# Attention and NF4 feed-forward kernel: first loads on two queues, a reordered opening with split products for the low-rank term, and four reorderings at the end

### What does this kernel compute?

```python
def _L0_xattn_ref(hidden_states, key_value_states, attention_mask, position_bias, ln_weight, w_q, w_k, w_v, w_out):
    x = _rmsnorm(hidden_states, ln_weight)
    h_q, h_k, h_v = x @ w_q.T, key_value_states @ w_k.T, key_value_states @ w_v.T   # (b, 128, 32, 128)
    score = jnp.einsum('bqhd,bkhd->bhqk', h_q, h_k) + position_bias[None]
    score = softmax of score where the mask allows, 0 elsewhere
    attn = jnp.einsum('bhqk,bkhd->bqhd', score, h_v).reshape(b, lq, H * DH)
    return hidden_states + attn @ w_out.T

def _L0_ffn_ref(x, w_codes, absmax, W_a, W_b):
    W = (NF4_CODE[w_codes].reshape(out_f, blocks, -1) * absmax[:, :, None]).reshape(out_f, in_f)
    return jnp.einsum('bsi,oi->bso', x, W) + SCALE * (x @ W_a @ W_b)

x = x + _L0_xattn_ref(_layernorm(x), ctx_4096, mask, ...)
x = x + _L0_ffn_ref(_layernorm(x), ...)
```

### What was edited?

In the opening, ScalarE issues the loads of the first keys' weights in two halves, and SyncE begins with the two halves of the first context block and the other blocks; halves are split into parts as they land. Ten more identity products come first. The low-rank factors are loaded later, three times each, at partitions 0, 32 and 64 of a tile cleared by VectorE, so that one fp32r product over 96 rows sums the three part products; all four such products follow the first keys and go to other banks. The first keys are opened and closed by finer waits, and the first values wait for the weights' halves one at a time, each of the first three also for a copy of a low-rank product. At the end, ScalarE copies the last head's first half of queries ahead of the second half of the attention output; VectorE makes the low part of the second feed-forward tile one tile earlier; and the last tile's product, addition and store are done in two halves of 256 columns.

```diff
--- before.py
+++ after.py
@@ -60,11 +60,12 @@
 SPLITS = 8
-EARLY_LORA = 3
 TURN_BEFORE = (5, 7)
 FFN_TRANSPOSE_BEFORE = 5
-WARM_UP = 4
+WARM_UP = 14
+STACKED = 3
+STACK = 32
 f32 = mybir.dt.float32
 f32r = mybir.dt.float32r
@@ -169,7 +170,9 @@
         ctx_sum = [ctx_raw[BLOCK_D], flat(wv_raw[:, 0:2, :]), ctx_raw[BLOCK_C], flat(wv_raw[:, 2:4, :])]
         lora_stage = [flat(k_raw[:, :, :])[:, i * D:(i + 1) * D] for i in range(2)] + [v[:, b, :] for b in (6, 7)]
         lora_stage = [t.rearrange("p (a b) -> p a b", a=2) for t in lora_stage]
-        wa, wb = (v[0:R, i, :] for i in range(2))
+        wa, wb = (v[0:STACKED * STACK, i, :] for i in range(2))
+        wa_parts, wb_parts = (xn_hi[0:STACKED * STACK, i, 0:D] for i in range(2))
+        wa_low, wb_low = slice(2 * STACK, 3 * STACK), slice(STACK, 2 * STACK)
         x_stage = [wv_raw[:, i, :] for i in range(4)] + two_tiles(flat_blocks(pT[:, :, :, :])) + [v[:, b, :] for b in (4, 5)]
         ffn_stage = [kT[:, i, f * D:(f + 1) * D] for i in range(2) for f in range(2)]
         mask_raw = codes[:, :].bitcast(u8).rearrange("p (b k) -> p b k", b=B)
@@ -223,13 +226,20 @@
                       [s_flat(0), w_ps[0][:, :], w_ps[1][:, :], w_ps[2][:, :]]]
         first_queries = [s_flat(1), w_ps[0][:, :]]
         next_queries = [w_ps[1][:, :], w_ps[2][:, :]]
-        lora_banks = [s_flat(1), s_flat(0), o_ps[0][:, :], o_ps[1][:, :]]
+        lora_banks = [o_ps[0][:, :], o_ps[1][:, :], o_ps[2][:, :], s_flat(1)]
         ctx_loaded = [sem(f"ctx_loaded{i}") for i in range(4)]
         x_loaded = [sem(f"x_loaded{i}") for i in range(2)]
         mask_loaded = sem("mask_loaded")
         lnw_loaded = sem("lnw_loaded")
         lora_loaded = sem("lora_loaded")
...
         lora_stored = sem("lora_stored")
         q_loaded = sem("q_loaded")
         k_loaded = sem("k_loaded")
@@ -342,11 +352,16 @@
                         sp.dma_start(pT[Q * k:Q * (k + 1), i, :, :],
                                      p_blocks[Q * i:Q * (i + 1), k, :, :]).then_inc(pT_loaded, 16)
-            sp.dma_start(wa, wa_d).then_inc(lora_loaded, 16)
-            sp.dma_start(wb, wb_d).then_inc(lora_loaded, 16)
-            load_k(0)
-            for block_at in range(4):
+            sp.dma_start(ctx_raw[0][:, 0:HT], ctx_d[0, :, 0:HT]).then_inc(ctx_first_loaded, 16)
+            sp.dma_start(ctx_raw[0][:, HT:T], ctx_d[0, :, HT:T]).then_inc(ctx_loaded[0], 16)
+            for block_at in range(1, 4):
                 sp.dma_start(ctx_raw[block_at], ctx_d[block_at]).then_inc(ctx_loaded[block_at], 16)
+            sp.wait_ge(lora_cleared, 2)
+            for i in range(STACKED):
+                sp.dma_start(wa[STACK * i:STACK * i + R, :], wa_d).then_inc(lora_loaded, 16)
+                sp.dma_start(wb[STACK * i:STACK * i + R, :], wb_d).then_inc(lora_loaded, 16)
             for hf in range(2):
                 sp.dma_start(resid[:, hf * HB:(hf + 1) * HB, :],
                              x_d[hf * HB:(hf + 1) * HB].rearrange("b t d -> t b d")).then_inc(x_loaded[hf], 16)
@@ -430,10 +445,14 @@
                 group(g, False)
             group(GROUPS - 1, True)
-            for b in range(B):
+            for b in range(B - 1):
                 sp.wait_ge(out_added, B * PAIRS + b + 1)
                 sp.dma_start(out_d[b], resid[:, b, :]).then_inc(stored, 16)
-            sp.wait_ge(stored, 16 * B)
+            for i in range(2):
+                at = slice(i * (D // 2), (i + 1) * (D // 2))
+                sp.wait_ge(out_added, B * PAIRS + B + i)
+                sp.dma_start(out_d[B - 1, :, at], resid[:, B - 1, at]).then_inc(stored, 16)
+            sp.wait_ge(stored, 16 * (B + 1))
         @block.gpsimd
         def _(pool):
@@ -723,25 +742,36 @@
                     copy(xn_hi[:, c, half(hf)], turn_banks[hf][c], scale=lnw[:, c:c + 1]).then_inc(xn_hi_done, 1)
+            act.dma_start(k_raw[:, 0:2, :], k_d[0, :, 0:2, :]).then_inc(k_first_loaded, 16)
+            act.dma_start(k_raw[:, 2:4, :], k_d[0, :, 2:4, :]).then_inc(k_loaded, 16)
             act.wait_ge(const_done, 2)
             copy(rms_b[:, 0:1], minus_half[:, 0:1])
+            act.wait_ge(k_first_loaded, 16)
+            copy(first_hi[:, 0:2, :], k_raw[:, 0:2, :]).then_inc(k_hi_done, 1)
+            act.wait_ge(ctx_first_loaded, 16)
+            copy(block_hi[0][:, 0, :], ctx_raw[0][:, 0:HT]).then_inc(ctx_first_hi, 1)
+            act.wait_ge(ctx_loaded[0], 16)
+            copy(block_hi[0][:, 1, :], ctx_raw[0][:, HT:T]).then_inc(ctx_hi_done, 1)
             act.wait_ge(k_loaded, 16)
-            copy(first_hi, k_raw[:, :, :]).then_inc(k_hi_done, PRODUCTS)
-            for n in range(4):
+            copy(first_hi[:, 2:4, :], k_raw[:, 2:4, :]).then_inc(k_hi_done, PRODUCTS - 1)
+            for n in range(1, 4):
                 split_first(n, block_hi[n], ctx_raw[n])
-            act.wait_ge(k_lo_done, PRODUCTS)
-            for c in range(EARLY_LORA):
-                lora_copy(c)
             copy_first_keys(0, 1, 0)
+            copy_first_keys(1, 0, 0)
+            act.wait_ge(lora_loaded, 32 * STACKED)
+            copy(wa_parts, wa).then_inc(lora_hi_done, 1)
+            copy(wb_parts, wb).then_inc(lora_hi_done, 1)
+            copy_first_keys(2, 1, 1)
             for half_at in range(2):
                 split_first_values(half_at)
-            copy_first_keys(1, 0, 0)
-            copy_first_keys(2, 1, 1)
+            act.wait_ge(k_lo_done, PRODUCTS)
+            for c in range(C):
+                lora_copy(c)
+            copy_first_keys(3, 0, 1)
             split_q(0)
-            copy_first_keys(3, 0, 1)
-            for c in range(EARLY_LORA, C):
-                lora_copy(c)
             stage_x(0)
             copy_first_values(0)
             copy_first_values(1)
@@ -818,8 +848,10 @@
                     exps(h, hf, by_blocks)
                 for hf in range(2):
                     normalise(h, hf, by_blocks)
+                    if last and hf == 1:
+                        drain_q(h + 1, 0, query_bank(j, 0))
                     attention(2 * (h - 1) + hf, j - 1, hf, s_flat(hf))
-                for hf in range(2):
+                for hf in range(1 if last else 0, 2):
                     drain_q(h + 1, hf, query_bank(j, hf))
                 if last:
                     return
@@ -896,6 +928,8 @@
             dve.memset(neg_max[:, :], 0.0).then_inc(attn_lo_done, 2)
+            for factor in (wa, wb):
+                dve.memset(factor, 0.0).then_inc(lora_cleared, 1)
             def tile_stats(b, before):
                 dve.bn_stats(stats[:, b, :], resid[:, b, :]).then_inc(stats_done, 1)
@@ -1032,10 +1066,19 @@
                 lo(ffn_weights(ctx_lo, c), wv_raw[:, c, :], ffn_weights(ctx_hi, c)).then_inc(ffn_lo_done, 1)
+            dve.wait_ge(k_hi_done, 1)
+            lo(first_lo[:, 0:2, :], k_raw[:, 0:2, :], first_hi[:, 0:2, :]).then_inc(k_lo_done, 1)
+            dve.wait_ge(ctx_first_hi, 1)
+            lo(block_lo[0][:, 0, :], ctx_raw[0][:, 0:HT], block_hi[0][:, 0, :]).then_inc(ctx_first_lo, 1)
+            dve.wait_ge(ctx_hi_done, 1)
+            lo(block_lo[0][:, 1, :], ctx_raw[0][:, HT:T], block_hi[0][:, 1, :]).then_inc(ctx_lo_done, 1)
             dve.wait_ge(k_hi_done, PRODUCTS)
-            lo(first_lo, k_raw[:, :, :], first_hi).then_inc(k_lo_done, PRODUCTS)
-            for n in range(4):
+            lo(first_lo[:, 2:4, :], k_raw[:, 2:4, :], first_hi[:, 2:4, :]).then_inc(k_lo_done, PRODUCTS - 1)
+            for n in range(1, 4):
                 split_first(n, block_lo[n], ctx_raw[n], block_hi[n])
+            for n, (parts, whole, rows) in enumerate(((wa_parts, wa, wa_low), (wb_parts, wb, wb_low))):
+                dve.wait_ge(lora_hi_done, n + 1)
+                lo(parts[rows, :], whole[rows, :], parts[rows, :]).then_inc(lora_lo_done, 1)
             dve.sem_inc(keys_added, ADDS)
             dve.sem_inc(values_added, 2 * ADDS)
             dve.wait_ge(x_loaded[0], 16)
@@ -1166,12 +1209,20 @@
                 ffn_stats(b)
                 if b == FFN_TRANSPOSE_BEFORE - 1:
                     xT_low(0)
+                if b == B - 2:
+                    xT_low(1)
             for b in range(B):
-                if b + 1 < B:
+                if 1 <= b < B - 1:
                     xT_low(b + 1)
                 dve.wait_ge(out_done, B * PAIRS + b + 1)
-                add(b, tile_ps[b % 4])
+                if b < B - 1:
+                    add(b, tile_ps[b % 4])
+            for i in range(2):
+                at = resid[:, B - 1, i * D // 2:(i + 1) * D // 2]
+                dve.wait_ge(out_done, B * PAIRS + B + i)
+                dve.tensor_tensor(at, tile_ps[(B - 1 + i) % 4][:, 0:D // 2], at, ALU.add).then_inc(out_added, 1)
         @block.tensor
         def _(pe):
@@ -1247,31 +1298,28 @@
                 pe.matmul(w_ps[0][:, 0:P], ident[:, :], ident[:, :], start=True, stop=True)
             def lora_tile(c):
```

(77 more changed lines are left out.)

### What does the profiler show before the change?

The page is one execution under the profiler, slowest core; times in us unless marked ns, Lnnn a source line. Parts: engine busy times, 40 slices in busy tenths (PEclk is TensorE's granted clock), DMA queues, the critical chain, the costliest instruction groups (busy, mean ns, idle before and its releaser), DMA issues.

```text
span 829.9 us, 15761 instructions
## 1 busy us (share of the span) xinstructions
PE 824.1 (99%) x4702; PEld 720.3 (87%) x4702; DVE 447.5 (54%) x754; ACT 445.6 (54%) x1297; POOL 535.3 (65%) x556
## 2 busy tenths in 40 slices
PE   9999999999999999999999999999999999999998
PEld 6888888988899888988889888998889888898886
DVE  5785655355634656245553556346562455636683
ACT  5766474464726555364644647355553646447632
POOL 0576778467875778756785578757787567855440
PEclk9999999999999999999999999999999999999999
DMA  8212332122211323113221222113230232311102
GB/s 326 90 42 90 107 94 68 54 92 66 93 36 58 98 68 97 26 69 98 79 89 54 92 66 92 38 55 97 69 96 24 71 98 68 104 41 51 46 13 89
DMA packets 50357, 64.46 MB, mean 78 GB/s; under 512 B 10752, under 2 KB 36480, under 8 KB 49312
## 3 DMA queue, kind: packets, MB, share of 16 engines
q1 hardware_dynamic: 50336, 64.20, 24.9%
HBM read 44.24 MB, written 4.19 MB: 58 GB/s over the span
## 4 chain that ended last, share of the span: by engine, by line
PE 94%; DVE 2%; ACT 2%; SPq 1%; DMA 0%; issue 0%; POOL 0%; POOLq 0%; ACTq 0%
PE w_ps L1184 44%; PE o_ps L1184 35%; PE s_ps L1220 6%; PE s_ps L1226 6%; SPq L342 1%; ACT p_blocks L652 1%; DVE stats L901 1%; DVE resid L1017 1%; PE s_ps L1184 1%; ACT p_blocks L603 1%; PE s_ps L1250 0%; PE o_ps L1250 0%; PE w_ps L1286 0%; PE w_ps L1241 0%; PE w_ps L1247 0%; DMA pT<-p_blocks 0%
## 5 line engine op out<-in xcount | busy, mean ns | idle before, releaser
L531 POOL TENSOR_SCALAR picked<-codes 128x256 f32<-128x256 int32 x112 | 124.3, 1110 | 19.2 <-POOL level L534 15.6
L496 POOL TENSOR_TENSOR p<-pos_raw,mask_add 128x1024 f32<-128x1024 f32 x32 | 69.6, 2175 | 103.1 <-ACT p_blocks L652 102.8
L652 ACT ACTIVATE p_blocks<-p,neg_max 128x128 f32<-128x128 f32 x248 | 96.1, 389 | 48.4 <-DVE neg_max L994 44.0
L534 POOL TENSOR_TENSOR level<-level,picked 128x256 f32<-128x256 f32 x112 | 90.6, 809 | 20.9 <-POOL picked L531 20.9
L468 POOL TENSOR_TENSOR ring_lo<-k_raw,ring_hi 128x256 fp32r<-128x256 f32 x105 | 76.5, 740 | 30.2 <-ACT ring_hi L603 27.3
L603 ACT ACTIVATE ring_hi<-k_raw 128x256 fp32r<-128x256 f32 x105 | 38.8, 414 | 101.0 <-POOL k_raw L458 101.0
L1017 DVE TENSOR_TENSOR resid<-o_ps,resid 128x512 f32<-128x512 f32 x102 | 68.7, 686 | 44.7 <-PE o_ps L1184 44.5
L1184 PE MATMUL w_ps<-ctx_hi,ring_hi 128*128 128x512 f32 x210 | 84.7, 403 | 0.0
L1184 PE MATMUL w_ps<-ctx_hi,ring_lo 128*128 128x512 f32 x210 | 82.1, 391 | 0.0
L1184 PE MATMUL w_ps<-ctx_lo,ring_hi 128*128 128x512 f32 x210 | 81.7, 389 | 0.0
L603 ACT ACTIVATE p_blocks<-p_blocks,row_scale 128x128 f32<-128x128 f32 x248 | 77.2, 391 | 1.1 <-DVE row_scale L1001 1.1
(11 more groups left out here) (229 smaller groups left out, 2289.8 us busy)
## 6 DMA issues: line engine op xcount, KB each, us to landing
pT<-p_blocks SPq DMA_DIRECT2D x480, 32.0 KB, 1.8
k_raw<-k_dram SPq DMA_DIRECT2D x16, 512.0 KB, 3.5
wv_raw<-wv_dram SPq DMA_DIRECT2D x8, 1024.0 KB, 4.8
q_raw<-q_dram SPq DMA_DIRECT2D x32, 256.0 KB, 3.7
wo_raw<-wo_dram SPq DMA_DIRECT2D x32, 256.0 KB, 4.0
resid<-x_dram SPq DMA_DIRECT2D x2, 1024.0 KB, 12.6
pos_raw<-pos_dram SPq DMA_DIRECT2D x32, 64.0 KB, 3.8
out_dram<-resid SPq DMA_DIRECT2D x8, 256.0 KB, 2.0
```

The lines of the kernel that those rows point to most:

```text
L496: pool.tensor_tensor(p[:, :, :], pos, mask_add[:, :, :], ALU.add).then_inc(bias_done, 1)
L531: then(pool.tensor_scalar((level if code == 0 else picked)[:, :], codes[:, :], float(code), NF4[code], match, ALU.mult))
L534: then(pool.tensor_tensor(level[:, :], level[:, :], picked[:, :], ALU.add))
L652: e = act.activation(out(b), p[:, b, :].rearrange("p (k c) -> p k c", c=Q), ACT.Exp, bias=neg_max[:, b:b + 1], accum_out=prob_sum[:, b:b + 1])
```

### How long did it take before?

| | before |
|---|---|
| median of 3 runs | 831.91 us (831.8 to 832.64) |
| profiled execution | 831.71 us, its span 829.9 us |
| TensorE busy | 824.1 us (99%), 4702 matmuls |
| TensorE weight load busy | 720.3 us (87%) |
| VectorE, ScalarE, GpSimd busy | 54%, 54%, 65% |
| share of TensorE in the chain that ended last | 94% |
| granted TensorE clock, mean | 1.000 |

### What happened to the run time?

The kernel needs nearly the same time, 0.33% less.

The changed kernel takes 829.43 us (median of 7 runs, 828.79 to 830.24) against 832.14 us before (831.8 to 832.64): ratio 0.9967, 95% interval 0.9957 to 0.9976. It is 2.7 us faster. The forecast was 827.1 us, that is 4.8 us faster than the 831.91 us known then, so the direction was right and the size was a little over half; the time lies on the upper edge of the range (829.4). The profiled execution of the changed kernel took 830.24 us (span 828.1 us), one of its slower ones; that of before took 831.71 us (span 829.9 us).

The account below looks back on a forecast made before the run. The prediction took TensorE to bound the kernel (busy in 99% of the span). Its gains, 3.6 us in the opening plus 0.5, 0.4 and 0.3 at the end, sum to 4.8 us: 827.1 us, range 825.5 to 829.4.

Parts of the forecast that it names:

- the opening: From the start to the first values: values begin near 19.6 us instead of 23.20, 3.6 us gained.
- the end: Last scores, second tile's low part and last tile: gains of 0.5, 0.4 and 0.3 us.
- TensorE bounds the kernel, and the opening's keys started late and slow: Whole kernel and opening: TensorE busy in 99% of the span; keys begin at 8.99 us, at about half pace for 4.40 us.
- the rise to full pace: Opening: dense warm-up brings TensorE's full pace at about 6 us.
- the end of the warm-up: Opening: the fourteen warm-up products end near 7.2 us, with the first parts of the loads ready by then.
- the gate of the first values: Opening: values' weights land perhaps 0.7 us earlier than 17.0; ScalarE's two 1.06 us copies and 0.6 us low-rank copy follow.
- what follows is TensorE without idle time, and the other engines' steps there start from its results: Stretch after the first values: TensorE has no idle time and other engines start from its results; no size of its own.
- copying half of the last queries earlier: End: the last scores wait 0.69 us for the query copy; copying one half earlier gives back about 0.5 us.
- the earlier low part of the second feed-forward tile: End: making the second tile's low part earlier ends a wait of 0.4 us.
- the last tile in halves: End: final addition falls from 0.69 to about 0.4 us, store slightly shorter, matmuls slightly costlier: 0.3 us gained.

### Why the gain was 2.7 us and not 4.8

The main cause of the measured 2.7 us (829.43 against 832.14 us) is the opening, by 2.8 us up to the first values, and the end, by 1.2 us. The main cause of what is missing is that the first group of heads gives part of the opening's lead back: 2.2 us in the profiled execution, and the first values came 0.85 us later than forecast. The profiled execution of the changed kernel took 830.24 us, 0.8 us above its median, so the usual loss is probably smaller; in the five other kernels with the new opening it was 0.8 to 2.2 us. The forecast's range allowed for no loss of this kind by name, so that the time lies at its edge is no proof of its mechanism behind the opening.

**Right: TensorE bounds the kernel, and the opening's keys started late and slow.** With the change the first key matmul starts at 7.24 us instead of 8.99, and the keys run 0.23 us apart from the first one, where before the first ten were 0.43 us apart (the eleven and thirty-nine matmuls that the forecast read from two windows each include one at the window's edge). The forecast put the rise to full pace at about 6 us, and the warm-up's matmuls went over from 0.21 to 0.11 us apart at 5.9 us. It put the end of the warm-up at 7.2 us, the end of the keys at 18.1 us and of the low-rank products at 19.0 us; the last warm-up matmul started at 6.73 us, the last key matmul at 18.12, the last low-rank product at 19.05. Putting the warm-up back to its old length showed its share: the keys were 0.43 us apart for 3.1 us, the first values started at 21.65 instead of 20.45 us, and the kernel took 830.88 us. So the warm-up is worth 1.2 us of the 2.8. The rest, 1.6 us, falls to the earlier loads, the finer waits and the low-rank products, which are cheaper and no longer stand ahead of the keys; it is a difference, and these were not tested one by one. The second issuing queue brought the data no sooner: the first half of the keys' weights was issued at 0.73 us, where all of them were issued at 1.63 us before, and ScalarE's copy began at 5.14 us against 5.15. The Trainium skill's page "DMA: Bandwidth & Descriptors", section "Issuing engines are not separate DMA queues", says that transfers started by several engines share the same 16 DMA engines and that only issue time is saved; this pair of numbers agrees. What the halves save is work ahead of the first product: the first key matmul needs 512 columns of weights and block copied and reduced to their low parts, where before it needed 1024.

**Wrong: the gate of the first values.** The forecast had the weights land at 16.3 us, 0.7 us earlier than before, let only ScalarE's copies follow, and came to 19.6 us, though these terms (two copies of 1.06 us and one of 0.6) add up to 19.0. The first values started at 20.45 us. Two things were left out of the sum. First, the low-rank factors are now loaded six times instead of twice, in the middle of the stream: between 9.5 and 12 us the transfers ran at 168 GB/s against 407 before, and the weights reached ScalarE at 17.74 us, 0.7 us later than before and not earlier. With the factors loaded once the rate was 316 GB/s and ScalarE had the weights at 16.29 us, yet the first values still began at 20.41 us. Second, VectorE must make the low part of these weights (1.22 us), with four statistics of x ahead of it, and the change itself gave VectorE more to do ahead of these: the low parts of the two low-rank factors, from 14.26 to 15.66 us, which wait for ScalarE's copies. So the statistics began at 15.68 us instead of 14.31, and the low part of the weights at 19.09 us instead of 18.10. With the old warm-up, where the weights reached ScalarE just as early (17.71 us), the factors' copies, the statistics and the low part all came 1.2 us later behind the slower keys, and so did the first values. With the factors loaded once and the low part moved ahead of two of the statistics, it began at 17.77 us and the first values at 19.85 us; but then TensorE waited 1.26 us for VectorE later in the opening, and the kernel took 830.33 us. The opening's price for an earlier start is VectorE's time, which the forecast did not count. The opening as a whole was forecast at 3.6 us and measured 2.75.

**Wrong: "what follows is TensorE without idle time, and the other engines' steps there start from its results".** This is the step that cost most in the profiled execution. TensorE's lead of 2.79 us at the scores of head 1 was 0.62 us at the scores of head 5. Two losses make this up.

- 0.53 us in a wait for a copy of keys at 70.67 us. All six kernels with the new opening lose 0.3 to 0.5 us between the scores of heads 1 and 2, and neither kernel with the old one does. In each the loss is what ScalarE's exponentials of head 1 come later, counted from the scores: 3.48 us behind them with the old opening, 3.81 to 4.01 with the new one. In five of the six, VectorE's low part of the queries took 1.10 to 1.21 us instead of 0.69, beside GpSimd's sums of keys. In the sixth, with VectorE's order changed in the opening, it took 0.69 us and 0.32 us were lost all the same: there ScalarE's copy of the queries came 0.3 us later, behind a copy that had waited for one of GpSimd's sums. GpSimd had not come forward with TensorE: its decoding starts when `absmax` has landed, at 32.23 us against 32.03 before. So both forms point to GpSimd's lag behind TensorE; that it is the cause is read from the rows and was not tested.
- 1.65 us between heads 4 and 5, since the blocks that SyncE moves for the transposed probabilities landed late. The undisturbed series of 16 moves takes 10.03 us; this one took 11.38 us, with one issue of 1.89 us instead of 0.59 beside a 16 KB load of instructions. In eight kernels the loss was the lateness of ScalarE's exponentials beyond 3.25 us after the scores, within 0.03 us. This loss is not bound to the new opening: with the old opening and the new end alone 0.42 us was lost in the same way. Nor does it stay in place: with the new opening and the old end, a program that is the same up to 760 us, 0.70 us was lost behind head 2 and 0.02 behind head 4, where the changed kernel lost nothing and 1.65 us. It differs between executions, and a single pair of profiles (1.8 us apart in span) thus says less than the medians (2.7 us apart). The profiled execution of the kernel before had no such loss at all; it took 831.71 us, below its medians of 831.94 to 832.56. By the traces the 16 KB loads go with TensorE's program: up to 155 us, 210 to 307 of its instructions, 253 on average, lie between two of them in the changed kernel. Whether they cause the long issues, and whether moving them away gives the time back, stays open: the kernel made to shift them, with a longer and narrower warm-up, began its keys at 14.39 us, took 836.38 us and settled nothing on that.

The Trainium skill's page "DMA: Bandwidth & Descriptors", section "Queues, rings and completion order", says that a DMA engine takes turns between its queues at the granularity of packets. By that rule the one 16 KB record, 1.39 us long in this trace, holds the blocks that share its DMA engine; no run here shows which engine served which.

**Right: the end.** The forecast had 0.5 us for copying half of the last queries earlier, 0.4 us for the earlier low part of the second feed-forward tile and 0.3 us for the last tile in halves, 1.2 us in all. From the scores of head 30 to the end of the span the kernel took 67.72 us before and 66.54 us after, 1.18 us less; with the new end alone 66.36 us, 1.36 us less, and that kernel took 830.51 us against 832.56. The parts: the wait for the query copy fell from 0.69 to 0.42 us, 0.27 us where 0.5 were forecast (to 0.22 with the new end alone); the wait of 0.4 us for the second tile's low part is gone; the last addition takes 0.42 us instead of 0.69. The halved tile's 24 matmuls of 256 columns start 0.12 us apart, 2.88 us in all, against 2.73 us for 12 of 512.

### What carries over to other kernels?

When a bound engine's work is moved forward, list for the first step behind it every engine that feeds it, with what stands ahead in its program; here the arrival of the weights and the end of VectorE's other work lay 0.3 us apart, and taking one away gave nothing. A lead is only kept if the feeding engines come forward too: read the slack of each wait in the stretch behind. When a change splits a product into parts, count also the copies and low parts that it adds, and where they stand: here 1.4 us of VectorE's time ahead of the statistics. In the first pass of a loop compare more than one profile of each kernel, and trust the medians.

### What did the runs show of the hardware that was not expected?

- TensorE's pace in the opening took two levels: 512-column matmuls 0.427 us apart and 0.227 us apart, which are the levels of 1.2 and 2.4 GHz, while the granted clock in the profile's rows read 1.00 in both stretches. The trace has no record of the granted clock for the slow stretch: the first record, at 1.00, starts at 13.34 us before, 5.87 us in the changed kernel, 10.34 us with the old warm-up and 20.38 us with the narrower one, each where the pace rises. So the pace of the matmuls has to be read beside the clock. The Trainium skill's page "TensorE: Matmul & The Clock Gate", section "Wait — 56ns, not 53.3ns?", gives 426.7 and 215.7 ns for such matmuls; the first agrees, the second is 5% below what this trace has. What TensorE did before the rise: with the short warm-up 2.08 us of warm-up, 3.35 us of waiting and 3.3 us of keys, up to 10.3 us; with the narrower warm-up 3.6 us of matmuls of 128 columns, 9.2 us of 16 columns and 6.0 us of keys, up to 20.4 us; in the changed kernel 4.3 us of warm-up.
- Float32 matmuls of 16 columns started 0.213 us apart in the narrower warm-up, exactly as those of 128 columns ahead of them.
- Six loads of 16 rows of 2 KB each took the stream from 407 to 168 GB/s for 2.5 us; two took it to 316.
- Loads of 16 KB on an instruction queue, mostly 0.9 to 1.5 us long: after 20 us every issue on SyncE that took over 0.85 us, in all eight kernels, ran beside one. They occur in the opening, in the first pass of the loop and again from 744 us on, and in none between.
